# Paired channels in the product banks of a selective scan, and a respaced row pass

## The diff under test

In the two banks of a tile, the products of channels 2m and 2m+1 now lie side by side: (image pair, m, token, parity) in place of (image pair | channel, token). The two banks are used as one run of 960 elements, the first image pair at the end of the first bank and the second at the start of the second. Each matmul therefore writes its columns as pairs of neighbours. The two scans of a tile are now one for the even and one for the odd channels of both image pairs; each still has 480 elements and reads every second element of the run. Decays and states are laid out to match. `scanned` and `wB_ready` count once a tile instead of twice, and the outer product of tile K waits for both scans of tile K-2, where before its first two matmuls waited for the first scan alone. The row pass is respaced: a convolution block every 13 slots, step-size blocks of 13 slots from slot 71, two of the pieces moved by one slot, and the loads of the second, third and fourth convolution input issued in units 1, 2 and 4 in place of 1, 3 and 5. Two waits of SyncE are on `wB_ready` in place of `seeded`.

```diff
...
-        dA = [sb(f"dA{v}", [P, NST, PAIRS_B, GD, SL]) for v in range(2)]
+        dA = [sb(f"dA{v}", [P, NST, 2, PAIRS_B, GD // 2, SL]) for v in range(2)]
...
-        hs = sb("hs", [P, RING, HP, GD, SL])
+        hs = sb("hs", [P, RING, 2, HP, GD // 2, SL])
...
-        CONV, LOW, BC, TURN, QUART, QLEN = 16, 60, 65, 72, 76, 12
+        CONV, LOW, BC, TURN, QUART, QLEN = 13, 53, 59, 66, 71, 13
...
+        def products(j):
+
+            whole = wB_ps[:, j % 2, :, :].rearrange("p b n -> p (b n)")
+            return whole[:, BANK - GD * SL:BANK + GD * SL]
+
+        def product_slots(j, b):
+
+            return products(j)[:, b * GD * SL:(b + 1) * GD * SL].rearrange("p (m t q) -> p t m q", t=SL, q=2)
 
         def by_four(row):
             return row[:, :].rearrange("p (a n) -> p a n", n=NST * PAIRS_B * TAU)
...
-                wait(sp, seeded, TILES * (y - 1) + 1 if not isinstance(y, int) or y > 0 else 0)
+                wait(sp, wB_ready, TILES * (y - 1) + 1 if not isinstance(y, int) or y > 0 else 0)
...
-                        wait(sp, seeded, NJ * unit)
+                        wait(sp, wB_ready, NJ * unit)
...
-                    if ahead and u in (1, 3, 5):
-                        load_halo(newer, (u + 1) // 2)
+                    if ahead and u in (1, 2, 4):
+                        load_halo(newer, (1, 2, 4).index(u) + 1)
...
                 j = NJ - 2 + half
-                pool.wait_ge(scanned, 2 * NJ * (NDG * y + u) + 2 * j + 2)
-                nc.gpsimd.tensor_tensor(carry[:, u, half, :, :], hs[:, j % RING, :, :, TS],
-                                        ones[:, 0:HP * GD].rearrange("p (b d) -> p b d", b=HP), ALU.mult
+                pool.wait_ge(scanned, NJ * (NDG * y + u) + j + 1)
...
 
-                if s == QUART:
+                if s == QUART + 1:
...
-                if t > 0 and o == 0:
+                if t > 0 and o == 1:
...
                 if j == 0:
                     dve.wait_ge(dA_ready, FILLS * (NDG * y + u) + FILLS)
                 dve.wait_ge(seeded, K + 1)
-                dve.wait_ge(wB_ready, 2 * K + 2)
+                dve.wait_ge(wB_ready, K + 1)
                 wait(dve, fanned, NST * (NDG * y + u) + st - 1)
                 if j in (2, 3):
                     wait(dve, carried, 2 * (NDG * y + u) + j - 3)
-                for i in range(HP):
-                    nc.vector.tensor_tensor_scan(
-                        hs[:, j % RING, i, :, :].rearrange("p d t -> p (d t)"),
-                        dA[u % 2][:, st, HP * half + i, :, :].rearrange("p d t -> p (d t)"),
-                        wB_ps[:, j % 2, i, 0:GD * SL], 0.0, ALU.mult, ALU.add).then_inc(scanned, 1)
+                for q in range(2):
+                    last = nc.vector.tensor_tensor_scan(
+                        hs[:, j % RING, q, :, :, :].rearrange("p b m t -> p (b m t)"),
+                        dA[u % 2][:, st, q, HP * half:HP * half + HP, :, :].rearrange("p b m t -> p (b m t)"),
+                        products(j).rearrange("p (n q) -> p q n", q=2)[:, q, :], 0.0, ALU.mult, ALU.add)
+                last.then_inc(scanned, 1)
 
...
-                if 0 <= t < DT and o == 10:
+                if 0 <= t < DT and o == 11:
...
                     pe.wait_ge(x_loaded[u % 4], 4 * TAU * (unit - u % 4) + 16 * TAU)
                     if u == 0:
                         pe.wait_ge(b_loaded[v], 8 * NB_LD * (y - v) + 16 * NB_LD)
+                wait(pe, scanned, K - 1)
                 for i in range(HP):
-                    wait(pe, scanned, 2 * K + i - 3)
                     p = HP * half + i
-                    by_time = wB_ps[:, j % 2, i, 0:GD * SL].rearrange("p (d t) -> p t d", t=SL)
                     for g in range(NG):
-                        last = nc.tensor.matmul(by_time[:, 1 + TAU * g:1 + TAU * g + TAU, :],
-                                                b_rows[v][:, (NG * st + g) * PAIRS_B + p, :],
-                                                x_diag[u % 2][:, :, NG * st + g, p, :],
-                                                start=g == 0, stop=g == NG - 1, skip_group_check=True)
-                    last.then_inc(wB_ready, 1)
+                        last = nc.tensor.matmul(product_slots(j, i)[:, 1 + TAU * g:1 + TAU * g + TAU, :, :],
+                                         b_rows[v][:, (NG * st + g) * PAIRS_B + p, :],
+                                         x_diag[u % 2][:, :, NG * st + g, p, :].rearrange("k t (m q) -> k t m q", q=2),
+                                         start=g == 0, stop=g == NG - 1, skip_group_check=True)
+                last.then_inc(wB_ready, 1)
...
-                pe.wait_ge(scanned, 4 * q + 4)
+                pe.wait_ge(scanned, 2 * q + 2)
...
                             c_cols[v][:, NST * p + st, g, :, :].rearrange("k h t -> k (h t)"),
-                            hs[:, (2 * st + p // HP) % RING, p % HP, :, 1 + TAU * g:1 + TAU * g + TAU],
+                            hs[:, (2 * st + p // HP) % RING, :, p % HP, :, 1 + TAU * g:1 + TAU * g + TAU
+                               ].rearrange("k q m t -> k m q t"),
                             start=g == 0, stop=g == NG - 1, skip_group_check=True)
...
             def seed(y, u, j):
 
                 K = NJ * (NDG * y + u) + j
-                act.wait_ge(wB_ready, 2 * K + 2)
+                act.wait_ge(wB_ready, K + 1)
                 if j < 2:
                     wait(act, carried, 2 * (NDG * (y - 1) + u) + j + 1)
-                    state = carry[:, u, j, :, :]
+                    state = carry[:, u, j, :, :].rearrange("p b (m q) -> p b m q", q=2)
                 else:
-                    state = hs[:, (j - 2) % RING, :, :, TS]
-                start = wB_ps[:, j % 2, :, 0:GD * SL].rearrange("p b (d t) -> p b d t", t=SL)[:, :, :, 0]
+                    state = hs[:, (j - 2) % RING, :, :, :, TS].rearrange("p q b m -> p b m q")
+                start = products(j).rearrange("p (b m t q) -> p b m t q", b=HP, t=SL, q=2)[:, :, :, 0, :]
                 nc.scalar.activation(start, state, ACT.Copy).then_inc(seeded, 1)
 
             def decay(unit, u, first, last):
...
-                        wait(act, scanned, 2 * NJ * (unit - 1))
+                        wait(act, scanned, NJ * (unit - 1))
...
                         d = 2 * f + i
                         step = nc.scalar.activation(
-                            dA[u % 2][:, :, :, d, 1:SL].rearrange("n s p t -> n p s t"),
+                            dA[u % 2][:, :, d % 2, :, d // 2, 1:SL].rearrange("n s p t -> n p s t"),
...
-                if s == TURN + 3:
+                if s == QUART - 1:
                     act.wait_ge(row_dve, by_dve(n, "b_rest"))
...
+                if t > 0 and o == 0:
+                    act.wait_ge(row_dve, by_dve(n, f"x_rest{t - 1}"))
+                    nc.scalar.activation(xs[1][:, :, (t - 1) * P:t * P], x_rest[:, :, :], ACT.Copy).then_inc(row_act, 1)
...
-                if o == 11:
-                    act.wait_ge(row_dve, by_dve(n, f"x_rest{t}"))
-                    nc.scalar.activation(xs[1][:, :, t * P:(t + 1) * P], x_rest[:, :, :], ACT.Copy).then_inc(row_act, 1)
 
...
```

More of the change, by code:

```diff
@@ L1051, in phase_scan @@
         RING = 4
+        BANK = 512
         ident = sb("ident", [P, P])
@@ L1095, in phase_scan @@
         xs = [sb(f"xs{j}", [P, NTT, DN], BF16) for j in range(NSP)]
-        wB_ps = ps("wB_ps", [P, 2, HP, 512])
+        wB_ps = ps("wB_ps", [P, 2, HP, BANK])
         dt_ps = ps("dt_ps", [P, 2, 512])
@@ L1144, in phase_scan @@
         w_x = a["L1_conv_w_x"].rearrange("(t p) n -> p t n", p=P)
-        A_log = hs[:, 0, :, :, :].rearrange("p b d s -> p (b d s)")[:, 0:DT * P].rearrange(
+        A_log = hs[:, 0, :, :, :, :].rearrange("p q b m s -> p (q b m s)")[:, 0:DT * P].rearrange(
             "p (t h n) -> p t h n", t=DT, h=2)
-        pick_f = hs[:DROW, 1, :, :, :].rearrange("p b d s -> p (b d s)")[:, 0:NQ * P].rearrange(
+        pick_f = hs[:DROW, 1, :, :, :, :].rearrange("p q b m s -> p (q b m s)")[:, 0:NQ * P].rearrange(
             "p (q h n) -> p q h n", q=NQ, h=2)
@@ L1371, in _ @@
                 nc.gpsimd.memset(c_cols[v][:, :, :, :, :], 0.0).then_inc(s_ready, 1)
-                nc.gpsimd.memset(dA[v][:, :, :, :, :], 0.0).then_inc(s_ready, 1)
+                nc.gpsimd.memset(dA[v][:, :, :, :, :, :], 0.0).then_inc(s_ready, 1)
             nc.gpsimd.memset(dtx[:, :], 0.0).then_inc(s_ready, 1)
@@ L1398, in keep_carry @@
                 j = NJ - 2 + half
-                pool.wait_ge(scanned, 2 * NJ * (NDG * y + u) + 2 * j + 2)
-                nc.gpsimd.tensor_tensor(carry[:, u, half, :, :], hs[:, j % RING, :, :, TS],
-                                        ones[:, 0:HP * GD].rearrange("p (b d) -> p b d", b=HP), ALU.mult
+                pool.wait_ge(scanned, NJ * (NDG * y + u) + j + 1)
+                nc.gpsimd.tensor_tensor(carry[:, u, half, :, :].rearrange("p b (m q) -> p q b m", q=2),
+                                        hs[:, j % RING, :, :, :, TS],
```

(1 more changed line is left out.)

## The program it belongs to

```python
x = _layernorm(src, ln1_g, ln1_b) @ w_in + b_in
x = gelu(depthwise_conv3x3(x, conv_w) + conv_b).reshape(B, L, Dn)
dt_raw, Bm, Cm = jnp.split(x @ w_x, [R, R + N], axis=-1)
dt = jax.nn.softplus(dt_raw @ w_dt + dt_bias)
A = -jnp.exp(A_log)

def step(h, inp):
    xt, dtt, Bt, Ct = inp
    dA = jnp.exp(dtt[:, :, None] * A)
    h = dA * h + (dtt * xt)[:, :, None] * Bt[:, None, :]
    y = jnp.einsum('bdn,bn->bd', h, Ct)
    return (h, y)
```

## Baseline

| what | value |
|---|---|
| median of three runs | 25613.28 us (25579.25 to 25625.88) |
| the profiled execution | 25624.05 us, span 25622.3 us |
| mean granted TensorE clock | 0.922 |
| busy: PE, DVE, ACT, POOL | 82%, 78%, 67%, 38% |
| stretch 9000 to 24000 us (scan phase) | PE 13032.89, DVE 13321.99, ACT 12297.37, POOL 7728.06 us of 15000 |

### One profiled run, no edit

One profiled execution on the slowest core, in us unless ns is written; L12 is line 12 of the kernel. 1 busy time (PEld: TensorE's weight loads), 2 busy tenths in 40 slices (PEclk: granted clock), 3 DMA queues, 4 the chain that ended last, 5 costly groups with the idle time before them and its releaser, 6 DMA issues. The chain is left out here.

```text
span 25622.3 us, 562693 instructions
## 1 busy us (share of the span) xinstructions
PE 20933.8 (82%) x141828; PEld 10630.3 (41%) x141828; DVE 19939.3 (78%) x24115; ACT 17118.4 (67%) x48102; POOL 9785.0 (38%) x22607
## 2 busy tenths in 40 slices
PE   8777777775788888888888888888888888888555
PEld 5455555553333333333333333333333333333333
DVE  4566666664799999998998999999989999898222
ACT  3344443443788888888888888888888888886111
POOL 0000000001455555555555555555555555553111
PEclk9888888887899999999999999999999999999777
DMA  4322222222222222222222222222222222221222
GB/s 149 105 74 72 74 73 72 73 73 58 53 50 50 52 52 52 51 51 50 52 51 51 50 50 52 52 52 52 50 50 51 51 50 50 50 51 38 77 74 73
DMA packets 4264327, 1545.09 MB, mean 60 GB/s; under 512 B 3422705, under 2 KB 4064882, under 8 KB 4260995
## 3 DMA queue, kind: packets, MB, share of 16 engines
q1 hardware_dynamic: 4260995, 1507.12, 26.6%
HBM read 996.62 MB, written 509.55 MB: 59 GB/s over the span
## 5 line engine op out<-in xcount | busy, mean ns | idle before, releaser
L1560 DVE TENSOR_TENSOR_SCAN s_hs<-s_dA,s_wB_ps 128x480 f32<-128x480 f32 x14336 | 15344.3, 1134 | 1603.2 <-ACT s_wB_ps L1747 1403.7
L1757 ACT ACTIVATE s_dA<-s_dt_ps,s_A_sb 128x224 f32<-128x224 f32 x28672 | 10605.8, 474 | 641.1 <-DVE s_hs L1560 613.2
L1621 PE MATMUL s_wB_ps<-s_x_diag,s_b_rows 126*128 126x224 bf16 x28672 | 7149.2, 396 | 465.6 <-DVE s_hs L1560 384.3
L1634 PE MATMUL s_dt_ps<-s_dt_rows,s_pick 72*128 72x448 bf16 x14336 | 4772.9, 382 | 1605.1 <-ACT s_dA L1757 1535.2
L1409 POOL TENSOR_TENSOR s_own<-s_fan,s_mask 128x224 f32<-128x224 f32 x3584 | 2250.2, 628 | 6666.5 <-ACT s_fan L1769 6655.7
L1621 PEld LDWEIGHTS s_wB_ps<-s_x_diag,s_b_rows 126*128 126x128 bf16 x28672 | 2761.2, 115 | 4534.4 <-DVE s_hs L1560 2665.7
L1647 PE MATMUL s_fan_ps<-s_hs,s_c_cols 128*32 128x224 f32 x57344 | 3790.3, 381 | 2.7 <-DVE s_hs L1560 2.7
L1634 PEld LDWEIGHTS s_dt_ps<-s_dt_rows,s_pick 72*128 72x128 bf16 x14336 | 1787.5, 125 | 4001.1 <-ACT s_dA L1757 3483.9
L1747 ACT ACTIVATE s_wB_ps<-s_hs 128x64 f32<-128x64 f32 x5376 | 1626.4, 303 | 1520.9 <-PE s_wB_ps L1621 1509.4
L1647 PEld LDWEIGHTS s_fan_ps<-s_hs,s_c_cols 128*32 128x32 f32 x57344 | 1735.0, 111 | 1349.8 <-issue 842.2
L942 ACT ACTIVATE b_probs<-b_scores,b_neg_max 128x256 f32<-128x256 f32 x1568 | 722.0, 473 | 2055.7 <-DVE b_neg_max L699 2055.7
(11 more groups left out here) (194 smaller groups left out, 21450.3 us busy)
## 6 DMA issues: line engine op xcount, KB each, us to landing
s_x_diag<-XR SPq DMA_DIRECT2D x6272, 36.0 KB
s_x_halo<-XI SPq DMA_DIRECT2D x672, 224.0 KB, 3.8
b_k_sel<-KT SPq DMA_DIRECT2D x1568, 64.0 KB, 1.9
b_v_sel<-VN SPq DMA_DIRECT2D x1568, 64.0 KB, 2.2
DTR<-s_dts SPq DMA_DIRECT2D x1344, 56.0 KB, 4.1
XR<-s_xs SPq DMA_DIRECT2D x2352, 32.0 KB, 1.9
s_dt_rows<-DTR SPq DMA_DIRECT2D x896, 84.0 KB
Y<-s_y_sb SPq DMA_DIRECT2D x896, 64.0 KB, 2.2
```

The costliest lines, as they stand in the source:

```text
L1560: nc.vector.tensor_tensor_scan(hs[:, j % RING, i, :, :].rearrange("p d t -> p (d t)"), dA[u % 2][:, st, HP * half + i, :, :].rearrange("p ...
L1621: last = nc.tensor.matmul(by_time[:, 1 + TAU * g:1 + TAU * g + TAU, :], b_rows[v][:, (NG * st + g) * PAIRS_B + p, :], x_diag[u % 2][:, :, ...
L1634: nc.tensor.matmul(dt_ps[:, f % 2, 0:T].rearrange("p (d n) -> p d n", d=2), pick[:, 2 * f // QD, :], dt_rows[v][:, d:d + 2, :], start=True ...
L1757: step = nc.scalar.activation(dA[u % 2][:, :, :, d, 1:SL].rearrange("n s p t -> n p s t"), dt_ps[:, f % 2, i * T // 2:(i + 1) * T // 2].re ...
```

## Measured

Change in run time: +1.4%.

| | median | range, runs |
|---|---|---|
| before | 25601.0 us | 25579.25 to 25625.88, 4 |
| after | 25940.85 us | 25920.39 to 26036.65, 4 |

The ratio is 1.014, 95% interval 1.0112 to 1.0167: the change makes the kernel slower, by about 340 us.

What follows compares the result with a forecast made beforehand. VectorE's scans set the scan phase's pace; at most about 1700 us of idle, in slots where gelu and step-size blocks load ScalarE, was winnable. 25613 - 430 + 100 gave about 25280 us; predicted 25290 us, range 24900 to 25750.

Steps and rivals of the forecast that it cites:

- the wider spacing: Row pass, where ScalarE is late: with sooner products, wins 6 to 10 us of the 32 us in a row.
- the convolution input at slot 13: Second convolution input, issued from 15106.49 us, lands about 15111.5, wanted at 15109.1: stall about 2 us a row, 100 us.
- The gain forecast for pairs and spacing together: Scan phase, where ScalarE is late: sooner products and wider row-pass spacing win 320 to 540 us in 54 rows.
- there VectorE has no gap: Between two first convolution pieces, 16 tiles take 34.17 us, 2.14 us each; the row's 32 us excess lies in other slots.
- the wide-strided write: Product matmuls of 224 columns, 397 ns: costs about 100 ns; pairs return most, a tile's products come some 0.2 us sooner.
- a scan reading every second element costs no more: VectorE scans: assumed to keep their length with as many elements as before; no row showed such a strided read.
- the other outcome that it considered: Strided read lengthens scans on the path; 5% (57 ns) over 14336 scans adds 800 us, near 26100 us; slower: chance 0.25.
- the coarser wait: First two product matmuls of a tile lose their earlier start: about neutral at an even pace.

## Afterwards

### Why the prediction was wrong

The kernel became slower, 25940.85 us against 25601.0 us, ratio 1.014, where 25290 us and "faster" had been forecast; the time lies outside the range of 24900 to 25750 us too. In what follows a slot is the place of one of the 128 tiles of a row, a unit is eight slots, and a slot in which nothing waits takes 2.09 us from its first scan to that of the next.

**The main cause.** The respacing of the row pass brings two engines to a transfer too early for the place where SyncE issues it. ScalarE comes to overwrite the single buffer of step sizes at slot 90, but the store of its old content is issued behind the loads of unit 11 (slots from 88), and lands only later: that slot took 9.67 us on average and 7.57 us at the least, where it took 2.21 us before. TensorE comes to the second convolution block at slot 13, while its input and weights are issued behind the other loads of the same unit: that slot took 6.67 us, where it took 2.09 us before. ScalarE and TensorE work in order, so the seeds and products stop with them and VectorE runs dry. With the respacing alone on the old banks the kernel took 26277.6 us beside 25588.75 us of before; with the paired banks alone it took 25346.75 us. With the kernel after and only the store of the first step-size block issued one unit sooner it took 25490.8 us, 450 us less; with the convolution input moved to the front of its unit as well, and the loads of B and C two units later, 25383.72 us. The forecast had nothing for the wait at slot 90, and about 2 us a row, 100 us in all, for the one at slot 13.

**Wrong by omission: the store at slot 90.** The forecast counted the wider spacing as a gain where ScalarE is late, and checked one transfer of those that the row pass depends on, the load of the second convolution input. The one that cost most is not in the diff at all: the stores of step sizes stayed in units 11, 12 and 14 while the work that needs them done moved from slot 94 to slot 90. Issuing that one store sooner took 450 us off, more than the 340 us by which the kernel had become slower.

**Wrong in size: the convolution input at slot 13.** The forecast compared the landing of the input, 15111.5 us, with the time at which TensorE wants it, 15109.1 us, and counted 2 us a row. It measured 4.6 us in slot 13 and 5.0 us in slots 12 to 15. The step that failed is the landing: it took the 3.8 us of the input and left out the weights (`conv_diag`), which TensorE waits for too and which are issued behind the input. In the kernel before, in the row that the forecast read:
```profile
15107.82 0.42 SPq L1227 DMA_DIRECT2D s_conv_diag<-CD  x1
```
and in its DMA view of 6300 to 23900 us (count, KB, median us to landing):
```profile
s_conv_diag<-CD SPq DMA_DIRECT2D x220, 192.0 KB, 4.7
```
So the weights are in place at about 15112.5 us, 3.4 us late, as an estimate. The wait of TensorE for them rose from 52.7 to 262.3 us, about 4 us a row, and in the row looked at in the trace the eight matmuls after the wait took 1.72 us instead of 0.96 us.

**Wrong: what the respacing gives.** With both transfers moved the kernel took 25383.72 us, no better than the paired banks alone at 25346.75 us. The passage of the gelu (slots 48 to 71) did become cheaper, but by the pairs: it took 60.24 us before, 60.16 us with the respacing alone, 57.62 us with the pairs alone and 57.68 us in the kernel after. The slots of the step-size blocks (72 to 127) did gain by the respacing once the store was in time: 138.49 us with both transfers moved against 142.01 us with the pairs alone. Slots 0 to 47 lost more than that, 105.52 against 100.93 us, 2.7 us of it at slot 31 in a new wait for `x_diag` (183.2 us in all), behind the loads of B and C that had been moved. Without that wait a row would take about 298.8 us in place of 301.5 us, 1.8 us less than with the pairs alone, which is an estimate of about 100 us in 54 rows from the slot times; no run tried it. The gain forecast for pairs and spacing together, 320 to 540 us, came out as the 242 us of the pairs alone.

**Wrong: "there VectorE has no gap".** The pace of 2.14 us between two convolution blocks was taken as that of an unbroken stretch, so that nothing could be won there and everything behind the gelu. Slot by slot the unbroken pace is 2.09 us, and the first two slots of a unit (slots 16 and 17, say) took 2.21 and 2.32 us. With the paired banks alone both took 2.09 us. Of the 5.3 us a row that the pairs won, 2.3 us lie in slots 0 to 47, where the forecast saw nothing to win, and only 0.4 us in the step-size slots 72 to 127, where it expected a gain.

**Right: what the layout does to the instructions.** The forecast said that the wide-strided write costs a 224-column matmul about 100 ns and pairs give most of it back: 397 ns became 285 ns. For a tile that is more than the 0.2 us that it counted: its four product matmuls kept TensorE busy 1.00 us before and 0.63 us after, and still the time won was less than forecast. It assumed that a scan reading every second element costs no more: 1134 ns became 1132 ns. So the other outcome that it considered, a scan longer by 5% and a time near 26100 us, did not occur. The Trainium skill, "SBUF — State Buffer", says in its section on the DMA port swizzle that PSUM has lines of 8 bytes, two fp32 values, and that non-contiguous patterns slow matmuls; the trace agrees for the matmuls, which were quicker once both values of such a pair are written together. For the scan, reading one value of each pair, no penalty showed.

**Right as far as shown: the coarser wait is about neutral.** In the new layout the first two matmuls of a tile wait for both scans of the tile two before. With the paired banks alone the products waited 1761.0 us for the scans, 384.3 us before, and the scans still waited less than before (1425.7 against 1603.2 us). By the order of the program each product has the length of the next tile's scans to get ready in, and the shorter matmuls fit into it. What the wait costs by itself was not measured.

### What to carry to other kernels

When work is moved to other slots of a software pipeline, list for each moved piece what it must find done (loads landed, single buffers stored) and where each of those transfers is issued in the order of the engine that issues them, also the ones that the change does not touch. A wait for a transfer costs its landing and all that its queue has still to issue before it; moving one store one unit forward turned a loss of 1.4% into a gain of 0.4%. Take a change with two parts apart before judging it: here one won 0.9% and the other lost 2.7%. Count a gain by the same slots in each part, too: the cheaper gelu looked like the work of the respacing and was that of the pairs.

### What the runs showed of the hardware

TensorE was granted less clock once its matmuls were shorter. The windows view of 9000 to 24000 us (busy time of each engine, granted clock, DMA share, GB/s), first before, then after, then with the paired banks alone:
```profile
9000.00:24000.00 15000.00, 13032.89 (x92995) 5830.12 (x92992) 13321.99 (x12577) 12297.37 (x36205) 7728.06 (x18947) 0.95 0.26 51
```
```profile
9000.00:24000.00 15000.00, 11646.32 (x92544) 5394.37 (x92545) 13170.71 (x12531) 12268.59 (x36198) 7708.14 (x18975) 0.88 0.25 49
```
```profile
9000.00:24000.00 15000.00, 11659.80 (x93186) 5421.43 (x93185) 13258.57 (x12592) 12306.38 (x36140) 7729.64 (x18887) 0.90 0.25 52
```
The mean clock fell from 0.95 to 0.90 with the layout alone: TensorE spent more of the stretch at the lower of its two levels (1.2 and 2.4 GHz). TensorE had idled more ahead of its products: 1761.0 us with the layout alone where it had been 384.3 us. In slots 88 to 91, where the store holds everything up, the mean over the slots and rows was 0.67 in the kernel after, where it had been 1.00 before; but it was 0.75 with the paired banks alone and 0.73 with the store issued sooner, so only a small part of that fall is due to the wait for the store. In the kernel after its other matmuls became longer in the mean, the contraction 418 ns instead of 381 ns and the spreading of step sizes 397 instead of 382 ns (406 and 387 ns with the layout alone). TensorE was still less busy than before, so this gave back only a part of what the pairs saved; how much of the time it cost was not measured apart.

That the 224-column product matmuls could be shortened by 28% without the scans becoming any slower, although these now read with a step of 8 bytes across two banks, had been an assumption, and is now a measurement: 1132 ns a scan of 480 elements.
